# Softmax denominators summed by ScalarE copies and VectorE instead of a TensorE product

**Trace summary.** The page is one execution under the profiler, slowest core; times in us unless marked ns, Lnnn a source line. Parts: engine busy times, 40 slices in busy tenths (PEclk is TensorE's granted clock), DMA queues, the critical chain, the costliest instruction groups (busy, mean ns, idle before and its releaser), DMA issues.

```text
span 1066.9 us, 17591 instructions
## 1 busy us (share of the span) xinstructions
PE 1040.0 (97%) x4844; PEld 865.3 (81%) x4844; DVE 869.9 (82%) x1275; ACT 860.4 (81%) x1675; POOL 762.4 (71%) x603
## 2 busy tenths in 40 slices
PE   7999999999999999999999999999999999999988
PEld 7889977888887888888877888888887888888867
DVE  6867877888888888888877788888887888888874
ACT  6567879988888888888888889898887888888871
POOL 2013459987786878788877888887876778687672
PEclk9999999999999999999999999999999999999999
DMA  8966656363556445354666555353547444353543
GB/s 324 298 191 208 202 160 181 93 187 81 167 145 170 147 120 148 103 170 112 183 166 178 170 138 176 110 165 91 175 129 181 133 134 137 108 159 87 146 122 101
DMA packets 101936, 165.37 MB, mean 155 GB/s; under 512 B 34224, under 2 KB 40784, under 8 KB 100688
## 3 DMA queue, kind: packets, MB, share of 16 engines
q1 hardware_dynamic: 101504, 164.22, 53.5%
q10 hardware_dynamic: 336, 0.02, 0.0%
HBM read 103.83 MB, written 26.28 MB: 122 GB/s over the span
## 4 chain that ended last, share of the span: by engine, by line
PE 87%; DMA 3%; SPq 2%; DVE 2%; ACT 2%; issue 1%; POOL 1%; ACTq 0%; POOLq 0%
PE bank L577 30%; PE bank L642 29%; PE bank L626 10%; PE lg_pair L600 5%; PE lg_pair L613 5%; DMA qa<-qa 3%; PE bank L694 2%; PE bank L697 2%; PE lg_pair L642 1%; PE lg_pair L725 1%; DMA res<-Wk 1%; PE bank L725 1%; SPq L484 1%; DVE o_lo L1031 1%; ACT qa L781 1%
## 5 line engine op out<-in xcount | busy, mean ns | idle before, releaser
L1210 POOL TENSOR_TENSOR p_lo<-probs,p_hi 128x512 fp32r<-128x512 f32 x256 | 326.0, 1293 | 179.3 <-ACT p_hi L878 178.5
L781 ACT CAST qa<-bank 64x512 fp32r<-64x512 f32 x256 | 148.8, 581 | 111.1 <-PE bank L577 106.1
L1004 DVE TRANSPOSE_TENSOR_REDUCE mred<-lg_pair 128x32 f32<-128x1024 f32 x128 | 159.9, 1250 | 96.0 <-PE lg_pair L600 96.0
L1185 POOL TENSOR_TENSOR o_f<-o_f,bc 128x512 f32<-128x512 f32 x128 | 166.2, 1299 | 90.0 <-DMA bc<-rows_d 89.1
L642 PE MATMUL bank<-o_hi,wo_hi 128*128 128x512 f32 x488 | 193.3, 396 | 0.0
L642 PE MATMUL bank<-o_lo,wo_hi 128*128 128x512 f32 x488 | 190.5, 390 | 0.0
L642 PE MATMUL bank<-o_hi,wo_lo 128*128 128x512 f32 x488 | 190.4, 390 | 0.0
L1112 DVE TENSOR_TENSOR o_f<-bank,o_f 64x512 f32<-64x512 f32 x256 | 173.7, 679 | 17.6 <-ACT o_f L885 0.8
L997 DVE TENSOR_TENSOR qb<-bank,qa 64x512 fp32r<-64x512 f32 x256 | 171.4, 670 | 8.7 <-ACT qa L781 4.6
L1192 POOL TENSOR_TENSOR o_lo<-o_f,o_hi 128x512 fp32r<-128x512 f32 x124 | 161.9, 1306 | 6.5 <-DMA v_d<-o_lo 3.4
L885 ACT COPY o_f<-bank 64x512 f32<-64x512 f32 x256 | 149.2, 583 | 9.4 <-POOL o_lo L1192 3.2
(11 more groups left out here) (168 smaller groups left out, 1635.1 us busy)
## 6 DMA issues: line engine op xcount, KB each, us to landing
bc<-rows_d SPq DMA_DIRECT2D x128, 256.0 KB
qa<-qa SPq DMA_DIRECT2D x128, 128.0 KB, 2.7
qb<-qa SPq DMA_DIRECT2D x128, 128.0 KB, 2.5
x_f<-x_d SPq DMA_DIRECT2D x36, 256.0 KB, 4.2
x_f<-xT SPq DMA_DIRECT2D x32, 256.0 KB, 4.2
res<-xT SPq DMA_DIRECT2D x32, 256.0 KB, 4.4
x_d<-res SPq DMA_DIRECT2D x32, 256.0 KB, 4.3
res<-x_d SPq DMA_DIRECT2D x28, 256.0 KB, 4.5
```

The source lines that it names most:

```text
L781: nc.scalar.copy(qa[0:D, buf, h, :], q_bank(k)[h * D:(h + 1) * D, :]).then_inc(qhi_done, 1)
L1004: nc.vector.tensor_reduce(mred[:, buf, :], lg_pair[buf][:, :].rearrange("p (b q) -> p b q", q=32), AX_X, ALU.max, apply_transpose=True).th ...
L1185: nc.gpsimd.tensor_tensor(o_f[:, k % OBUF, :], o_f[:, k % OBUF, :], bc[:, k % BBUF, :], ALU.mult).then_inc(on_done, 1)
L1210: nc.gpsimd.tensor_tensor(p_lo[:, h, :], probs[:, h, :], p_hi[:, h, :], ALU.subtract).then_inc(plo_done, 1)
```

**Timings so far.**

| | before |
|---|---|
| time, median of 3 runs | 1064.4 us (1063.1 to 1069.4) |
| the profiled execution | 1068.71 us, span 1066.9 us |
| PE busy | 1040.0 us (97%) |
| DVE busy | 869.9 us (82%) |
| ACT busy | 860.4 us (81%) |
| POOL busy | 762.4 us (71%) |
| granted TensorE clock, share of full speed | 0.998 |

**Task.**

```python
# B, HW, C, T, CT = 2, 2048, 512, 128, 1024; 16 heads of 64
q = hidden_states @ Wq;  k = encoder_hidden_states @ Wk;  v = encoder_hidden_states @ Wv
# each reshaped to (B, heads, rows, 64)
logits = jnp.einsum('bhqd,bhkd->bhqk', q, k) * 64 ** -0.5
col_bias = jnp.zeros((HW, T), logits.dtype)
col_bias = col_bias.at[:, token_indices_A].set((-20.0 * (1.0 - mask_A))[:, None])
col_bias = col_bias.at[:, token_indices_B].set((-20.0 * (1.0 - mask_B))[:, None])
probs = jax.nn.softmax(logits + col_bias[None, None, :, :], axis=-1)
out = jnp.einsum('bhqk,bhkd->bhqd', probs, v)          # heads joined again
out = out @ Wo + bo + hidden_states
```

**Modification.** The product by `comb` and the tables it needs go away. ScalarE copies the four 32-partition blocks of `dsum` side by side into the first 32 partitions of the even logits bank (`side_sums`). VectorE reduces them to `s_all`, turns that with a 32x32 block transpose, and takes the reciprocals. This stands behind `join_o` in VectorE's order; it stood ahead of `sums`. The first logits product of the next pair in that bank waits for the reduction (`s_all_done`) and no more for the reciprocals. `rec` has 32 partitions of 128 instead of 128 of 32, and a pair's reciprocals are spread in two transfers of 64 partitions each. `m_side` has a tile of its own.

```diff
@@ -52,7 +52,7 @@
     sup_d = nc.dram_tensor("sup_d", (4, HW), F32, kind="Internal").ap()
-    rows_d = nc.dram_tensor("rows_d", (2, 8, 4, Q), F32, kind="Internal").ap()
+    rows_d = nc.dram_tensor("rows_d", (2, 4, 4, 2, Q), F32, kind="Internal").ap()
     x1_d = nc.dram_tensor("x1_d", (C, ROWS), F32, kind="Internal").ap()
@@ -90,14 +90,11 @@
         dsum = sb("dsum", [P, 2, P], F32)
-        rec = sb("rec", [P, 32], F32)
         mred = sb("mred", [P, 2, 32], F32)
-        ident = sb("ident", [P, P], F32)
         warm = sb("warm", [P, 1], F32)
-        m_side = ident[0:32, :].rearrange("r (c g) -> r c g", g=NB)
+        m_side = sb("m_side", [32, 32, NB], F32)[:, :, :]
         m_all = tok[0:32, 64:96].bitcast(F32R)
-        comb = sb("comb", [P, 32], F32)
         bo_s = sb("bo_s", [P, LAYERS, XT], F32)
@@ -119,6 +116,9 @@
         ext = tok[:, T:T + LAYERS * T].rearrange("p (l t) -> p l t", l=LAYERS)
+
+        s_all = tok[0:32, T:2 * T]
+        rec = tok[0:32, 2 * T:3 * T]
         MR = 2 * HW // P
@@ -269,10 +271,6 @@
-        def sum_bank(n):
-            return lg_ps[0][0][:, P:P + 32]
-
-
@@ -282,6 +280,9 @@
                 eng.wait_ge(x_lo2_done, XT * (c - 1) + t + 1)
+
+
+        s_side = lg_ps[0][0][0:32, :].rearrange("r (c g) -> r c g", g=NB)
@@ -479,9 +480,10 @@
                 for j in range(4 * n - 7 if n > 1 else 0, 4 * n - 4 if n > 1 else 0):
-                    sp.wait_ge(bc_in[j % BBUF], 16 * (j // BBUF + 1))
+                    sp.wait_ge(bc_in[j % BBUF], 32 * (j // BBUF + 1))
                 for r in range(4):
-                    sp.dma_start(rows_d[n % 2, :, r, :], rec[:, :]).then_inc(row_in, 16)
+                    sp.dma_start(rows_d[n % 2, :, r, :, :].rearrange("i h (b q) -> (h b) i q", q=32),
+                                 rec[:, :].rearrange("p (i q) -> p i q", q=32)).then_inc(row_in, 16)
@@ -490,9 +492,9 @@
                 need(sp, on_done, k - BBUF + 1)
-                sp.dma_start(bc[:, k % BBUF, :], rows_d[n % 2, 2 * i:2 * i + 2, :, :].rearrange("h r q -> (h r) q")
-                             .unsqueeze(1).to_broadcast([8, 16, Q]))\
-                  .then_inc(bc_in[k % BBUF], 16)
+                for h in range(2):
+                    sp.dma_start(bc[h * D:(h + 1) * D, k % BBUF, :],
+                                 rows_d[n % 2, i, :, h, :].unsqueeze(1).to_broadcast([4, 16, Q])).then_inc(bc_in[k % BBUF], 16)
@@ -592,7 +594,7 @@
                 if k > 2 and (k - 2) % 4 == 0:
-                    pe.wait_ge(rec_done, (k - 2) // 4)
+                    pe.wait_ge(s_all_done, (k - 2) // 4)
                 if k == 1:
@@ -626,12 +628,6 @@
                 mm.then_inc(pv_done, 1)
-
-            def denominators(n):
-
-                pe.wait_ge(ds_done, 4 * n + 4)
-                pe.wait_ge(p_done, (4 * n + 4 if 4 * n + 4 < LAST else LAST - 2) + 1)
-                pe.matmul(sum_bank(n), dsum[:, n % 2, :], comb[:, :], start=True, stop=True).then_inc(sum_done, 1)
@@ -672,7 +668,7 @@
                     pe.wait_ge(mrow_done, LAST)
-                    pe.wait_ge(rec_done, LAST // 4)
+                    pe.wait_ge(s_all_done, LAST // 4)
                     pe.wait_ge(p_done, LAST - 1 if at < 4 else LAST)
@@ -752,8 +748,6 @@
                     project_out(u, (0, 1))
-                if k > 0 and k <= LAST and k % 4 == 0:
-                    denominators(k // 4 - 1)
                 if k < GROUPS:
@@ -786,6 +780,13 @@
                     nc.scalar.copy(m_side[:, :, g], mred[32 * g:32 * g + 32, k % 2, :]).then_inc(mt_done, 1)
+
+
+            def side_sums(n):
+                act.wait_ge(ds_done, 4 * n + 4)
+                need(act, s_all_done, n)
+                for g in range(NB):
+                    nc.scalar.copy(s_side[:, :, g], dsum[32 * g:32 * g + 32, n % 2, :]).then_inc(st_done, 1)
@@ -914,6 +915,8 @@
                     probs_high(k)
+                if k > 0 and k <= LAST and k % 4 == 0:
+                    side_sums(k // 4 - 1)
                 if k == 0:
@@ -1093,17 +1091,22 @@
             def sums(k):
-                need(dve, sum_done, k // 4 - 1)
+                need(dve, st_done, NB * (k // 4 - 1))
                 dve.wait_ge(p_done, k + 1)
...
             def reciprocals(n):
-                dve.wait_ge(sum_done, n + 1)
-
+                dve.wait_ge(st_done, NB * n + NB)
+                if n == 0:
+                    dve.wait_ge(ext_out, 16 * LAYERS)
+                nc.vector.tensor_reduce(s_all[:, :], s_side[:, :, :], AX_X, ALU.add).then_inc(s_all_done, 1)
+                dve.wait_ge(s_all_done, n + 1)
                 need(dve, row_in, 64 * n)
-                nc.vector.reciprocal(rec[:, :], sum_bank(n)).then_inc(rec_done, 1)
+                nc.vector.transpose(rec[:, :], s_all[:, :]).then_inc(s_turned, 1)
+                dve.wait_ge(s_turned, n + 1)
+                nc.vector.reciprocal(rec[:, :], rec[:, :]).then_inc(rec_done, 1)
@@ -1144,14 +1147,14 @@
                     full_max(k + 1)
-                if k > 0 and k <= LAST and k % 4 == 0:
-                    reciprocals(k // 4 - 1)
                 if ok(k):
...
                     join_o(k - 1)
+                if k > 0 and k <= LAST and k % 4 == 0:
+                    reciprocals(k // 4 - 1)
                 if k + 1 < GROUPS:
@@ -1180,7 +1183,7 @@
             def normalise(k):
-                pool.wait_ge(bc_in[k % BBUF], 16 * (k // BBUF + 1))
+                pool.wait_ge(bc_in[k % BBUF], 32 * (k // BBUF + 1))
                 pool.wait_ge(oun_done, 2 * k + 2)
```

More of the change, by code:

```diff
@@ L199, in two_cross_attentions @@
         ds_done = sem("ds_done")
-        sum_done = sem("sum_done")
+        st_done = sem("st_done")
+        s_all_done = sem("s_all_done")
+        s_turned = sem("s_turned")
         olo_done = sem("olo_done")
@@ L232, in two_cross_attentions @@
         C_AT = [0, 2, 3, 4]
-        BIAS_STEPS = 3 + 3 + 4 + 3 + 4
+        BIAS_STEPS = 2 + 4 + 3 + 4
         DVE_CONSTS = BIAS_STEPS + LAYERS * (2 * NI + 2 + 2)
@@ L960, in table_rows @@
                 link(nc.vector.tensor_copy(row_s[:, 0:1], ints[:, 32:33]))
-                link(nc.vector.tensor_scalar(ident[:, :], tok[:, 0:P], row_s[:, 0:1], None, ALU.is_equal))
             def table_sums():
-                link(nc.vector.tensor_tensor(comb[:, :], ident[:, 0:32], ident[:, 32:64], ALU.add))
-                for n in (64, 96):
-                    link(nc.vector.tensor_tensor(comb[:, :], comb[:, :], ident[:, n:n + 32], ALU.add))
                 for n, lo in enumerate((EXT, EXT + 2)):
```

**Estimate beforehand.** The prediction took TensorE to bound the kernel. Each fourth step, without its product but with a bank wait, becomes 0.4 us longer, 32 times, 13 us on 1064.4: 1077 us forecast, range 1062 to 1094 us.

**Outcome.** The edit cost 8.1% of the run time.

The changed kernel took 1152.5 us (median of 4 runs, 1148.6 to 1159.7) against 1065.9 us: a ratio of 1.081, 95% interval 1.078 to 1.084. One more run of the kernel before moved its median from 1064.4 to 1065.9 us. The change costs 87 us, and the time lies outside the predicted range.

The account below looks back on a forecast made before the run.

Parts of the forecast that it names:

- the first mechanism: Start of the step after the sums: TensorE waits for the logits bank until VectorE, behind its joins, has added the sums.
- The products are worth 0.28 us each, 9 us: TensorE, each fourth step: removing the 32 denominator products saves at most 0.28 us each, 9 us, under 1%.
- TensorE waits some 0.7 us for the bank: Each fourth step: reduction ends near 509.7, bank wanted at 509.0; step about 7.95 us, 0.4 longer, 32 times, 13 us.
- The other three steps stay at 7.25 us: Steps without the sums: no change from 7.25 us, since ScalarE and VectorE start each from TensorE.
- The spread is issued twice, and this adds nothing for the likeliest case: DMA queue: a pair's spread issued twice, mostly inside the slack of the probabilities' low parts; nothing added, only upper end stretched.
- The reciprocals come some 4 us later and hold up the DMA queue: DMA queue: reciprocals some 4 us later, mostly inside the low parts' slack; nothing added for the likeliest case.
- small knock-on delays: Upper end of the range, 1094 us: stretched by later reciprocals holding up the DMA queue and spreads issued twice.

**Why the prediction was wrong.**

The direction was right, slower, and so was the first mechanism. The size was not: some 12 us forecast (1077 from 1064.4), 87 measured.

**The main cause.** Two things make most of the loss. The larger is the new work of ScalarE and VectorE in each fourth step, one behind the other: added together to the kernel before, with its product and its transfers left alone, four copies and three VectorE operations cost 43 us (ratio 1.040), while the VectorE operations alone cost 9.6 and the copies alone 1.1, which cannot be told from zero. The other is the form in which the halves are spread: with the source's four rows outermost they cost 33 us in the kernel before (1.031), and with the broadcast dimension of 16 outermost, same bytes and same number of transfers, the changed kernel went from a ratio of 1.081 to one of 1.050. A third and smaller part, 14 us, came back when ScalarE's and VectorE's new work was moved to an earlier place in the step, with the broadcast outermost (1121 to 1107 us). The products taken away give back 9 us by the trace. 1066 + 43 - 9 + 33 + 14 makes 1147 us, against 1152 measured. The sum takes the parts as independent, and they are not quite: the order of the spreads' source was worth 33 us with the sums late and 48 with the sums early.

**"The products are worth 0.28 us each, 9 us."** This held as far as the trace shows it: steps in which TensorE waits for nothing take 7.25 us in the runs without products, as those without one did before.

**"TensorE waits some 0.7 us for the bank."** Right in kind, and mis-sized. In the run with the broadcast outermost, where slow transfers do not blur it, the step with the sums takes 8.56 us, where 7.95 was forecast: a wait of 1.3 us, and 0.6 us more than forecast makes some 20 us in 32 steps. The joins began 6.19 us after the step's first product, just as forecast. The reduction was priced at 0.27 us after one that reads 128 elements of a partition; the new one reads 512 and takes 0.68. The product began 0.26 us after the reduction's end, which was put at nothing.

**"The other three steps stay at 7.25 us."** In the changed kernel they took 7.37, 7.97 and 7.69, so the forecast missed what was measured. With the broadcast outermost and nothing else changed they took 7.38, 7.34 and 7.25: most of what they lost belongs to the transfers, and some 0.1 us in the step after the sums is left. VectorE's transpose (0.30 us) and the reciprocal of four times the columns (0.94, where the one before took 0.36) were never priced, because they stand behind the reduction that TensorE waits for. They cost little there, but they set the size wherever that wait is gone. When TensorE's wait for the bank was taken away, TensorE waited for the output bank instead, 1.36 us, and the time did not fall; the copies were longer in that run, so it is no clean price. When the copies and the VectorE operations were moved to an earlier place in the step (the sums early), TensorE waited 1.40 us for the joins, 34.7 us in all, as long as it had waited for the bank. Cutting the three VectorE operations to a quarter of their columns then gave back 24 us (1107 to 1083). VectorE's other operations in a step add up to 6.4 us, and with 1.9 more they are longer than TensorE's 7.25.

**"The spread is issued twice, and this adds nothing for the likeliest case."** This step failed most plainly, with 33 us. The forecast saw the second issue and the later reciprocals, and did not look at the order of the source's dimensions, which went from 8 rows outermost to 4. GpSimd's wait for spreads rose from 89 to 237 us and fell to 39 with 16 outermost; the duplicated queries landed in 3.8, 2.7 and 2.3 us in the changed kernel, the one before, and the one with 16 outermost. The Trainium skill has the rule in "DMA: Bandwidth & Descriptors", section "Rules for kernel authors": an outermost dimension of c below 16 confines the transfer to at most c engines. The order of these landings agrees with it.

**"The reciprocals come some 4 us later and hold up the DMA queue", at no price.** They came 5.3 us later in their step with the broadcast outermost, and SyncE's queue, which issues in order, waited 32 times for them, 97.9 us in all, against 2.9 us before. With the sums early this wait was 1.8 us, TensorE's wait for duplicated queries fell from 17.3 to 4.2 us, and 14 us came back, while the gap made by the sums stayed as long. So the late reciprocals are the likely cause of these 14 us. The granted clock went from 0.989 to 0.997 in the same run, and the two were not taken apart.

**The range.** Its upper end, 1094 us, was drawn for small knock-on delays. Either of the two large terms alone, 43 or 33 us on 1066, ends above it.

What stays open: the last 5 us or so, what the lower clock of the changed kernel (0.988 of full speed, against 0.998) costs by itself, and why moving the sums early gave nothing (1155 us) as long as the slow transfers were there. In that run the duplicated queries landed later still, in 4.4 us.

**What to carry to other kernels.**

Work that is moved from the engine that sets the pace to two others is paid where it stands in their order: write out the whole step of each receiving engine, and follow the second engine's work behind the first's, since two additions that each fit may not fit in series. Price an operation by a row with the same number of elements in a partition, whatever its number of partitions, and price all operations behind the one that somebody waits for. When a transfer is split or its layout changed, look at the slowest dimension of both sides: here a broadcast dimension of 16 could be put outermost, since the rows below it are equal, and that was worth 33 us. And ask what waits behind an operation that comes later: here a whole queue of DMA issues did.

**What the runs showed of the hardware.**

- The order of a DMA's source dimensions alone, 4 rows outermost against a broadcast of 16, moved the median landing of the duplicated queries on the same queue from 3.8 to 2.3 us and the kernel from 1152 to 1121 us.
- VectorE's reduction, transpose and reciprocal on 32 partitions grow with the elements of a partition: 0.68, 0.30 and 0.94 us for 512, 128 and 128 elements, 0.28, 0.20 and 0.34 us for 128, 32 and 32. The reciprocal of 128 partitions by 32 took 0.36, about as long as the 0.34 of 32 by 32.
- ScalarE's 32x128 copy took 0.26 us into the bank in f32, and 0.48 us into SBUF as bf16, both with a stride of four elements.
- Short gaps were followed by a lower clock in one run: after waits of 0.35 and 1.36 us, TensorE ran at half its speed (1.2 GHz in place of 2.4) for some 3.5 us, and its products then started 0.43 us apart instead of 0.23. Its windows; each row has the stretch, its length, the busy time of PE, PEld, DVE, ACT and POOL, the granted clock as a share of full speed, the DMA share and GB/s:

```profile
541.00:544.90 3.90, 3.90 (x18) 3.21 (x18) 1.63 (x4) 3.73 (x9) 3.90 (x4) 1.00 0.43 97
548.90:552.40 3.50, 3.50 (x9) 2.73 (x10) 3.44 (x6) 2.26 (x7) 1.54 (x2) 0.51 0.42 113
552.60:556.00 3.40, 3.40 (x16) 2.79 (x15) 2.29 (x4) 1.98 (x4) 3.19 (x4) 1.00 0.60 164
```

The kernel is the one with the wait for the bank taken away. This step took 11.15 us, where most of its kind in that run took 9.55 to 9.6, so the fall of the clock after two gaps of 1.7 us together cost some 1.6 us more.
